# Layer-norm statistics moved from ScalarE to VectorE, and row products moved from VectorE to GpSimd and ScalarE

**Trace summary.** One profiled execution on the slowest core, in us unless ns is written; L12 is line 12 of the kernel. 1 busy time (PEld: TensorE's weight loads), 2 busy tenths in 40 slices (PEclk: granted clock), 3 DMA queues, 4 the chain that ended last, 5 costly groups with the idle time before them and its releaser, 6 DMA issues.

```text
span 224.0 us, 3321 instructions
## 1 busy us (share of the span) xinstructions
PE 216.5 (97%) x1140; PEld 172.0 (77%) x1140; DVE 167.0 (75%) x273; ACT 84.5 (38%) x160; POOL 97.9 (44%) x126
## 2 busy tenths in 40 slices
PE   8899799999999999999999999999999999999995
PEld 6456578677877788887888888888888888888884
DVE  6788999699999934877999999997764852262223
ACT  3289998554436230143136232341243211340000
POOL 8533665605344539991218366553654215000000
PEclk9999999999999999999999999999999999999999
DMA  5899500534300011344453525323206000002222
GB/s 147 303 394 396 223 1 0 97 94 136 70 31 1 3 44 51 97 133 148 106 178 94 148 65 166 92 96 100 89 3 187 0 0 0 3 3 93 94 94 94
DMA packets 15938, 22.81 MB, mean 102 GB/s; under 512 B 2224, under 2 KB 9392, under 8 KB 15792
## 3 DMA queue, kind: packets, MB, share of 16 engines
q1 hardware_dynamic: 15056, 22.18, 31.3%
q10 hardware_dynamic: 864, 0.40, 0.7%
HBM read 15.23 MB, written 7.34 MB: 101 GB/s over the span
## 4 chain that ended last, share of the span: by engine, by line
PE 79%; DVE 10%; DMA 7%; ACT 1%; issue 1%; SPq 1%; POOLq 0%; DVEq 0%
PE bank L901 16%; PE bank L903 16%; PE bank L902 16%; PE bank L1063 13%; PE bank L912 11%; DMA xs<-in_x 4%; PE bank L923 3%; DVE ohL L629 2%; PE bank L979 2%; DMA u_sb<-u_dram 2%; DVE g_scr L667 2%; DVE ohW L633 1%; DVE uh L676 1%; DMA u_dram<-u_col 1%; DVE hT_lo L698 1%
## 5 line engine op out<-in xcount | busy, mean ns | idle before, releaser
L440 POOL TENSOR_TENSOR A<-A,stage 128x296 f16 x33 | 26.2, 793 | 29.3 <-ACT stage L539 25.7
L1063 PE MATMUL bank<-A,h_lo 128*128 128x512 f32 x64 | 25.3, 396 | 0.0
L1063 PE MATMUL bank<-A,h_hi 128*128 128x512 f32 x64 | 25.2, 394 | 0.0
L901 PE MATMUL bank<-V_hi,pT_hi 128*128 128x512 f32 x64 | 25.0, 391 | 0.0
L902 PE MATMUL bank<-V_lo,pT_hi 128*128 128x512 f32 x64 | 24.9, 390 | 0.0
L903 PE MATMUL bank<-V_hi,pT_lo 128*128 128x512 f32 x64 | 24.9, 389 | 0.0
L901 PE MATMUL bank<-hT_hi,GT_hi 128*128 128x512 f32 x64 | 24.9, 389 | 0.0
L902 PE MATMUL bank<-hT_lo,GT_hi 128*128 128x512 f32 x64 | 24.9, 389 | 0.0
L903 PE MATMUL bank<-hT_hi,GT_lo 128*128 128x512 f32 x64 | 24.9, 389 | 0.0
L629 DVE TENSOR_TENSOR ohL<-bank,lo_b 128x1024 bf16<-128x1024 bf16 x33 | 22.5, 681 | 0.9 <-PE bank L923 0.8
L497 ACT ACTIVATE h2f<-xs,nmr,rstd 128x512 f32<-128x512 f32 x8 | 6.5, 816 | 36.6 <-POOL nmr L419 36.6
(11 more groups left out here) (138 smaller groups left out, 499.8 us busy)
## 6 DMA issues: line engine op xcount, KB each, us to landing
turned_dram<-turned SPq DMA_DIRECT2D x32, 128.0 KB, 2.3
pT_f<-turned_dram SPq DMA_DIRECT2D x8, 512.0 KB, 3.3
xs<-in_x SPq DMA_DIRECT2D x4, 512.0 KB, 9.1
out_dram<-o_sb SPq DMA_DIRECT2D x7, 256.0 KB, 2.0
wv_raw<-in_wv SPq DMA_DIRECT2D x1, 1024.0 KB, 12.3
wk_rows<-in_wk SPq DMA_DIRECT2D x1, 1024.0 KB, 13.2
wq_rows<-in_wq SPq DMA_DIRECT2D x1, 1024.0 KB, 12.3
rows_dram<-rows_tn SPq DMA_DIRECT2D x16, 64.0 KB, 1.9
```

The costliest lines, as they stand in the source:

```text
L440: nc.gpsimd.tensor_tensor(part, f(part), stage[q % STAGES][:, :, :], ALU.add).then_inc(added, 1)
L901: mm(out, lhs[0][a], rhs[0][b], start=(first and k == 0), stop=False)
L1063: last = mm(bank[AGG_BANK[n]][:, :], h2[hl][:, h, m * P:(m + 1) * P], A[:, h, half * HALF:(half + 1) * HALF], start=(h == 0 and hl == 0), ...
```

**Starting point.**

- median of 3 runs: 225.2 us
- profiled execution: 225.79 us, span 224.0 us
- PE busy: 216.5 us (97%)
- DVE busy: 167.0 us (75%)
- ACT busy: 84.5 us (38%)
- POOL busy: 97.9 us (44%)
- 20 to 30 us of the span, busy of 10 us: PE 8.49, DVE 9.57, ACT 9.71, POOL 5.09
- 30 to 40 us: PE 10.00, DVE 9.79, ACT 9.03, POOL 6.78
- 50 to 60 us: PE 9.81, DVE 10.00, ACT 4.48, POOL 4.94
- first matmul of the scores (L901): at 81.58 us
- waits of PE after 80 us: none listed
- granted TensorE clock: 1.00 in every stretch

**Task.**

```python
# src, dst: the edge list, sorted by dst
h = jnp.maximum(_layernorm(x, axis=-1), 0.0)        # (x - mean) / sqrt(var + 1e-5)
# layer 0: attention masked by the adjacency
q, k, v = h @ Wq + bq, h @ Wk + bk, h @ Wv + bv
adj = zeros((N, N)).at[src, dst].set(1.0)
a = q @ k.T / sqrt(512)
a = a * adj + (1.0 - adj) * -1e6
x = x + softmax(a, axis=-1) @ v
h = jnp.maximum(_layernorm(x, axis=-1), 0.0)
# layer 1: mean over the neighbours, then a linear map
agg = segment_sum(h[src], dst) / maximum(deg, 1.0)[:, None]
x = x + (h + alpha * (agg @ W.T + b))
```

**Patch.** ScalarE's two passes per row tile (L515, L518) and GpSimd's mean go; VectorE takes mean and variance with `bn_stats` and `bn_aggr` (steps st0 to st7). VectorE's fused product and sum (L707) goes; GpSimd multiplies the row tile by u (steps mul) and ScalarE sums it with a Copy that accumulates (steps dot). The last step of the row term is now after G7 on VectorE (negc). The first four transposes use PSUM banks 6, 2, 6, 3 instead of bank 6 alone. Three loads of edge data become one, and so do those of bq, bk and alpha. The padding of A's rows is 24, not 20, so that the pitch is 1072 words. All four orders are new: ahead of G0 on TensorE stand 5 count batches, not 12, and 3 stand behind G7. Some small tiles (xsum, c_f, bb and others) have other addresses.

```diff
-PAD = 20
+PAD = 24
...
-PE_ORDER = ("Mk0 Mk1 bb c3 M0 c2 M1 T0 c1 M2 c1 T1 c1 M3 c1 T2 c1 T3 c2 G0 G1 c1 G2 G3 c1 V0 c1 V1 c2 V2 c2 V3 c1 V4 V5 c2 "
-            "V6 c2 G4 c3 G5 c2 G6 c2 V7 c2 G7")
-ACT_ORDER = ("sum0 sum1 sq0 k0 k1 sq1 k2 sum2 sum3 k3 M0 rows0 k4 rows1 T0 sq2 sq3 k5 M1 T1 k6 rows2 k7 M2 k8 T2 rows3 M3 k9 "
-             "T3 sum4 sum5 wv0 sq4 k10 sq5 wv1 sum6 sum7 sq6 rows4 sq7 rows5 G0 k11 k12 G1 rows6 G2 k13 k14 rows7 T4 G3 V0 "
-             "V1 k15 k16 V2 k17 k18 k19 T5 V3 T6 V4 k20 k21 T7 k22 k23 V5 k24 V6 G4 k25 k26 G5 k27 k28 G6 k29 k30 V7 k31 G7 "
-             "k32")
-DVE_ORDER = ("o3 bb o4 M0 o2 T0 o1 M1 T1 o2 T2 M2 M3 o1 T3 gsum o1 usum wv0 turn4 wv1 G0 o1 G1 dot0 o2 turn5 G2 o1 dot1 o1 "
-             "turn6 G3 T4 V0 dot2 o1 V1 turn7 dot3 V2 T5 o1 dot4 o1 T6 V3 o2 T7 dot5 V4 o3 dot6 V5 o2 V6 o3 dot7 G4 o1 G5 G6 "
-             "V7 G7")
-POOL_ORDER = ("mean0 add0 norm0 add1 mean1 add2 norm1 add3 add4 add5 add6 add7 mean2 add8 add9 norm2 mean3 norm3 add10 add11 "
-              "add12 add13 add14 add15 add16 add17 add18 add19 add20 add21 add22 add23 add24 add25 add26 add27 add28 add29 "
-              "add30 add31 add32")
+PE_ORDER = ("Mk0 Mk1 c1 bb M0 M1 T0 c1 M2 T1 c1 M3 c1 T2 T3 c1 G0 c1 G1 G2 G3 c1 V0 c1 V1 c2 V2 c1 V3 c2 V4 c2 V5 c2 V6 c2 "
+            "G4 c2 G5 c4 G6 c2 V7 c3 G7 c3")
+ACT_ORDER = ("M0 rows0 k0 T0 rows1 M1 k1 T1 rows2 rows3 M2 M3 wv0 k2 T2 T3 rows4 k3 G0 wv1 k4 rows5 G1 k5 G2 G3 V0 k6 dot0 "
+             "k7 T4 rows6 V1 k8 dot1 k9 k10 rows7 V2 dot2 k11 T5 k12 V3 dot3 V4 k13 k14 T6 k15 V5 dot4 dot5 k16 T7 V6 k17 "
+             "k18 k19 k20 k21 k22 G4 k23 k24 G5 k25 k26 G6 dot6 k27 k28 k29 k30 k31 V7 G7 dot7 k32")
+DVE_ORDER = ("o1 st0 st1 o1 st2 o1 bb M0 o1 st3 st4 o1 T0 T1 o1 M1 st5 M2 M3 T2 T3 turn4 o1 usum gsum wv0 G0 wv1 o1 st6 G1 "
+             "G2 turn5 st7 o2 T4 o2 G3 turn6 o2 V0 o1 turn7 V1 o2 T5 o1 V2 o1 T6 o1 V3 T7 V4 o4 V5 o3 V6 o1 G4 o3 G5 o2 G6 "
+             "V7 G7 negc0")
+POOL_ORDER = ("norm0 norm1 add0 norm2 add1 add2 add3 add4 add5 mul0 mul1 add6 norm3 add7 mul2 add8 mul3 add9 add10 mul4 add11 "
+              "add12 mul5 add13 add14 mul6 add15 add16 add17 add18 add19 add20 add21 add22 add23 mul7 add24 add25 add26 add27 "
+              "add28 add29 add30 add31 add32")
 TURNED = 4
+T_BANK = (6, 2, 6, 3)
...
+        edges_i = place("edges_i", [P, 2 * ET + NB], I32, r_e)
+        src_i, dst_i, mid_i = edges_i[:, 0:ET], edges_i[:, ET:2 * ET], edges_i[:, 2 * ET:]
...
-                    sp.dma_start(mid_i[:, :], mid_d.partition_broadcast(P)).then_inc(ld_mid, 16)
-                    sp.dma_start(src_i[:, :], src_d).then_inc(ld_edges, 16)
...
-            def minus_mean(t):
-                pool.wait_ge(summed, t + 2)
-                nc.gpsimd.tensor_scalar(nmean[:, t:t + 2], xsum[:, t:t + 2], -1.0 / D, None, ALU.mult).then_inc(centred, 2)
-
             def norm0(t):
 
-                pool.wait_ge(squared, t + 2)
+                pool.wait_ge(stats, t + 2)
                 two = slice(t, t + 2)
-                link(nc.gpsimd.tensor_scalar(var_e[:, 0, two], xsq[:, two], 1.0 / D, EPS, ALU.mult, ALU.add))
+                link(nc.gpsimd.tensor_scalar(var_e[:, 0, two], mv[:, two, 1], EPS, None, ALU.add))
                 link(nc.gpsimd.tensor_tensor(rstd[:, 0, two], var_e[:, 0, two], nhalf[:, :], ALU.pow))
-                nc.gpsimd.tensor_tensor(nmr[:, 0, two], nmean[:, two], rstd[:, 0, two], ALU.mult).then_inc(normed, 2)
+                for i in (t, t + 1):
+                    nc.gpsimd.tensor_scalar(nmr[:, 0, i:i + 1], mv[:, i, 0:1], rstd[:, 0, i:i + 1], -1.0, ALU.mult,
+                                            ALU.mult).then_inc(normed, 1)
...
+            def row_product(n):
+
+                pool.wait_ge(relu, n + 1)
+                pool.wait_ge(u_back, 16)
+                if n >= 2:
+                    pool.wait_ge(dots, n - 1)
+                nc.gpsimd.tensor_tensor(uh[n % 2][:, :], h1[:, n, :], u_sb[:, :], ALU.mult).then_inc(products, 1)
...
-            act.dma_start(dst_i[:, :], dst_d).then_inc(ld_edges, 16)
-            act.dma_start(bqk[:, 0, :], bq_d).then_inc(ld_bqk, 16)
-            act.dma_start(bqk[:, 1, :], bk_d).then_inc(ld_bqk, 16)
-            act.dma_start(alpha[:, :], alpha_d.partition_broadcast(P)).then_inc(ld_b, 16)
+            act.dma_start(edges_i[:, :], edges_d).then_inc(ld_edges, 16)
+            act.dma_start(vecs[:, :], vecs_d).then_inc(ld_bqk, 16)
...
-                if step == "sum":
-                    if n % 2 == 0:
-                        act.wait_ge(ld_x[n // 2], 16)
-                    nc.scalar.activation(h1[:, n, :], xs[:, n, :], ACT.Copy, accum_out=xsum[:, n:n + 1]).then_inc(summed, 1)
-                elif step == "sq":
-                    act.wait_ge(centred, n + 1 )
-                    nc.scalar.activation(h1[:, n, :], xs[:, n, :], ACT.Square, bias=nmean[:, n:n + 1],
-                                         accum_out=xsq[:, n:n + 1]).then_inc(squared, 1)
...
+                elif step == "dot":
+                    act.wait_ge(products, n + 1)
+                    nc.scalar.activation(uh[n % 2][:, :], uh[n % 2][:, :], ACT.Copy, accum_out=c_f[:, n:n + 1]).then_inc(dots, 1)
...
-                        act.wait_ge(dots, n + 1)
+                        act.wait_ge(products, n + 1)
...
+                elif step == "st":
+                    stats0(n)
...
-                elif step == "dot":
-
-                    dve.wait_ge(relu, n + 1)
-                    dve.wait_ge(u_back, 16)
-                    if n >= 2:
-                        dve.wait_ge(dots, n - 1)
-                    nc.vector.tensor_tensor_reduce(
-                        out=uh[n % 2][:, :], in0=h1[:, n, :], in1=u_sb[:, :], scale=1.0, scalar=0.0, op0=ALU.mult, op1=ALU.add,
-                        accum_out=c_f[:, n:n + 1]).then_inc(dots, 1)
-                    if n == NT - 1:
-                        dve.wait_ge(dots, NT)
-                        dve.wait_ge(bb_kept, 1)
-                        link(nc.vector.tensor_scalar(negc[:, :], c_f[:, :], bb[:, :], None, ALU.add))
-                        nc.vector.tensor_scalar(negc[:, :], negc[:, :], -1.0, NEG, ALU.mult, ALU.add).then_inc(c_ready, 1)
+                elif step == "negc":
+                    dve.wait_ge(dots, NT)
+                    dve.wait_ge(bb_kept, 1)
+                    link(nc.vector.tensor_scalar(negc[:, :], c_f[:, :], bb[:, :], None, ALU.add))
+                    nc.vector.tensor_scalar(negc[:, :], negc[:, :], -1.0, NEG, ALU.mult, ALU.add).then_inc(c_ready, 1)
...
-                    if n >= 1:
-                        pe.wait_ge(hT_lo, n)
+                    if n == 2:
+                        pe.wait_ge(hT_lo, 1)
+                    if n % 2:
+                        pe.wait_ge(proj_lo, n // 2 + 1)
                     for k in range(KD):
-                        last = nc.tensor.transpose(bank[6][:, k * P:(k + 1) * P], h1[:, n, k * P:(k + 1) * P],
+                        last = nc.tensor.transpose(bank[T_BANK[n]][:, k * P:(k + 1) * P], h1[:, n, k * P:(k + 1) * P],
...
+                    if i in (4, 5):
+                        pe.wait_ge(hT_lo, 2 * (i - 3))
```

More of the change, by code:

```diff
@@ L70, in window @@
     return STEP * u
-assert LEFT <= PAD and SPAN - LEFT <= PAD and NT * SPAN <= 512
+assert PITCH % 16 == 0 and LEFT <= PAD and SPAN - LEFT <= PAD and NT * SPAN <= 512
 assert P * (SPAN // APART + 1) * (WIN // STEP + 1) < EXACT
-PE_ORDER = ("Mk0 Mk1 bb c3 M0 c2 M1 T0 c1 M2 c1 T1 c1 M3 c1 T2 c1 T3 c2 G0 G1 c1 G2 G3 c1 V0 c1 V1 c2 V2 c2 V3 c1 V4 V5 c2 "
-            "V6 c2 G4 c3 G5 c2 G6 c2 V7 c2 G7")
-ACT_ORDER = ("sum0 sum1 sq0 k0 k1 sq1 k2 sum2 sum3 k3 M0 rows0 k4 rows1 T0 sq2 sq3 k5 M1 T1 k6 rows2 k7 M2 k8 T2 rows3 M3 k9 "
-             "T3 sum4 sum5 wv0 sq4 k10 sq5 wv1 sum6 sum7 sq6 rows4 sq7 rows5 G0 k11 k12 G1 rows6 G2 k13 k14 rows7 T4 G3 V0 "
-             "V1 k15 k16 V2 k17 k18 k19 T5 V3 T6 V4 k20 k21 T7 k22 k23 V5 k24 V6 G4 k25 k26 G5 k27 k28 G6 k29 k30 V7 k31 G7 "
-             "k32")
@@ L119, with gnn_kernel @@
 NPROJ = len(PROJ)
-def gnn_kernel(nc, x_d, src_d, dst_d, mid_d, wqT_d, wkT_d, wk_d, wq_d, bqrow_d, bkrow_d, u_d, turned_d, rows_d, wv_d, wT_d, bq_d, bk_d, bv_d, b_d, alpha_d, out_d):
+def gnn_kernel(nc, x_d, edges_d, wqT_d, wkT_d, wk_d, wq_d, bqrow_d, bkrow_d, u_d, turned_d, rows_d, wv_d, wT_d, vecs_d, bv_d, b_d, out_d):
     with ExitStack() as ctx:
@@ L147, in gnn_kernel @@
         r_hT, r_G, r_V = (region(32 * KB) for _ in range(3))
+        at[0] += (-(at[0] + PAD * 4)) % 64
         r_A = region(NT * PITCH * 4)
@@ L208, in gnn_kernel @@
                  for i in range(STAGES)]
-        mid_i, col_i = (place(n, [P, NB], I32, r_W1 + 15 * KB + 512 + 256 * i) for i, n in enumerate(("mid_i", "col_i")))
+        col_i = place("col_i", [P, NB], I32, r_W1 + 15 * KB + 512)
         past_w = place("past_w", [P, 1], F32, r_W1 + 15 * KB + 992)
@@ L223, in gnn_kernel @@
         wt_raw = place("wt_raw", [P, KD, D], F32, r_W1 + 8 * KB)
```

(113 more changed lines are left out.)

**After the run.** New time over old: 1.0083, so slower.

The changed kernel took 226.74 us, the median of 5 runs (226.44 to 227.43), against 225.2 us before. The medians are 0.7% apart; the ratio of the fast runs of the two kernels, which is not that of the medians, is 1.0083, 95% interval 1.0051 to 1.0115. It is slower by 0.8%. The profiled execution took 226.73 us, with a span of 224.7 us.

A forecast was written before the change was run, and what follows sets the result against it. TensorE was taken to set the time, with gains only ahead of the first score matmul: 1.4 us from an earlier G0 plus 0.8 us of later gaps, 225.2 - 2.2 = 223.0 us, range 221.3 to 225.2.

The forecast's parts named there:

- The step that failed: TensorE from the first score matmul (81.58 us): waits for nothing, work ahead unchanged, so only bringing that point forward can pay.
- G0 earlier, less the counts moved behind it: TensorE before the scores: G0 starts at about 24.9, not 28.36; seven count batches behind it cost 2.0 us; 1.4 us gained.
- The later gaps: TensorE behind G0: gaps of 0.37 and 0.43 us, laid to VectorE's wait for u, and smaller waits go; 0.8 us net.
- The late row term: negc, behind G7 on VectorE: should stay hidden, since the first score tiles take over 5 us.
- The rival that was named: VectorE, full from 50 to 60 us, delays G and V; TensorE waits 0.4 us for eight banks; 226.5 us; slower: 0.12.

**Why the prediction was wrong.**

The forecast was 223.0 us, faster by 1%, with 221.3 to 225.2 as the range. The measured time was 226.74 us, 0.8% slower. Two things lie in these 3.7 us: some 1.6 us of slower matmuls that the forecast had no term for, and a forecast gain of 2.2 us that never came.

**The main cause.** The change slowed matmuls that it doesn't touch, by moving tiles. The line `at[0] += (-(at[0] + PAD * 4)) % 64`, which puts the rows of A at a multiple of 64 bytes, shifted M, wv, pT and wt by 32 bytes. Their starts, divided by 256 bytes, then no longer leave the same rest as those of hT, V and agT, with which they are multiplied. Such matmuls started every 0.2333 us, not every 0.2270. That costs the 192 matmuls of the attention 192 x 0.0061 = 1.2 us, the output 84 x 0.0061 = 0.5 us, and the projections about 0.7 us (46.0 us of projection work between G0 and the scores, 45.3 in the same order with matching tiles; worked out from starts). The aggregation gives 128 x 0.0019 = 0.2 us of it back. That makes 2.2 us, where the medians with and without the line differ by 1.65 us, in two sets of runs; the half us between is open. With that line alone removed the changed kernel took 225.09 us, 1.0017 (0.9981 to 1.0053) of the kernel before; with the line in place it was 1.0083. The old order with only a 32-byte gap behind A took 227.43 us, 1.0104. And with hT, GT and V moved by 32 bytes, so that all tiles leave the same rest again, the changed kernel took 225.24 us though the slow tiles had stayed where they were.

**The step that failed.** The prediction said that TensorE's work ahead of the scores stays the same, and that, as TensorE waits for nothing behind their start, bringing that start forward is all that can change the time. The amount of work is the same and the start did come forward, by 1.36 us. But the pace of the work isn't the same, on either side of that point: behind it the changed kernel took 2.1 us longer. The whole diff showed the reason (PAD, PITCH and the line for A), and the prediction didn't look at it as something that moves other tiles.

**G0 earlier, less the counts moved behind it: right in kind, too large.** The step said that G0 would start 3.5 us earlier and that seven count batches behind it would take 2.0 us back, 1.4 us gained. With the rests equal in both (all tiles of the old kernel moved by 32 bytes; hT, GT and V of the changed one), G0 started at 27.60 us in the old order and at 24.63 in the new, 3.0 us earlier, and the counts between G0 and the scores took 7.0 and 9.2 us, 2.2 us back: 0.8 us gained. Part of the difference is the profiled execution of the kernel before, with 225.79 us and G0 at 28.36. Most later runs of it lay near 224.7 us.

**The later gaps: wrong.** The step said that TensorE's gaps behind G0, of 0.37 us ahead of 40.60 and 0.43 ahead of 47.79, came while VectorE waited for u, and that 0.8 us of such gaps would go. The trace of the kernel before has that wait between the two, from 42.2 to 43.9 us:

```profile
43.86 0.69 DVE L707 CUSTOM_DVE_ANT_0 uh<-h,u_sb 128x512 f32<-128x512 f32 x1 [1.69 <-DMA u_sb<-u_dram]
```

So it can't have made the first gap, and whether it made the second wasn't tried. In the pair with equal rests the waits for the low parts of G did go (0.7 us in two pieces in the old order), but others took their place: 0.9 us for ScalarE's copies of the counts out of PSUM, in three pieces, and 0.3 us for a one-hot tile that VectorE made late. In sum the idle time between G0 and the scores was 1.0 us in the old order and 1.3 us in the new. Three of the deferred count batches stand where TensorE waits for a buffer.

**The late row term: nearly right.** The step said that it would stay hidden. There was a wait of 0.3 to 0.4 us for the first low part of the transposed P. In a kernel with the row term moved earlier the wait was gone, and the time changed by less than the runs' spread (226.61 against 226.98 us).

**What the order is worth.** In the pair with equal rests the scores started at 80.35 us, not 80.65, which is 0.3 us gained; from there to the end it was 143.0 us, not 142.4, 0.6 us lost. The new order is therefore worth nothing: 223.3 us of span against 223.1. The two ratios that bear on it, 1.0017 (0.9981 to 1.0053) and 1.0039 (1.0006 to 1.0072), show no gain either, and the second would allow a small loss. The starts in the two timelines show where the 0.6 us went: from the last score matmul to the first one of the attention 0.73 us, not 0.31, with the wait above in it; 0.1 us behind the first score matmul; and the aggregation's matmuls 0.0007 us slower each, 128 x 0.0007 = 0.1 us. A and h2 stand otherwise to each other in these two kernels; that this is the reason is argued, not shown.

**The rival that was named** was a VectorE too full to keep up, eight waits of 0.4 us and 226.5 us. The time came out near it by luck, as its mechanism did not occur: all waits of TensorE over the span were 3.9 us in the changed kernel, against 4.7 us before.

**What to carry to other kernels.**

Where tiles are placed by hand, a new pitch, a pad or an alignment moves every tile behind it, and the pace of a matmul can depend on that: compare the distance between the starts of matmuls of each kind before and after, also in stages that the diff doesn't touch. For matmuls like these (fp32, 128x512, a weight load each) keep both operands at the same rest within 256 bytes, and move tiles by multiples of 256; other types and widths were not tried. Before gaps of a few tenths of a us are added up from one profiled execution, look at how far that execution lies from the median; here the one of before was 0.6 us above its own median and 1 us above the later ones.

**What the runs showed of the hardware.**

- A 128x512 fp32 matmul with its weight load started every 0.2266 to 0.2274 us in the scores, the attention and the output where moving and stationary tile left the same rest within 256 bytes. In the attention it started every 0.2326 to 0.2334 us where the rests differed by 32, 64 or 128 bytes. It holds with either one as the shifted tile: pT is stationary; and wt, the moved one of the output, gave 0.2333 us at differences of 32 and 128 bytes.
- At a difference of 64 bytes the rule has exceptions, which are open. The output's matmuls took 0.2333 us in the old kernel with 64 bytes behind A, and 0.229 in the changed kernel with 32. The projections of V, in which wv is moved, took 0.2297 and 0.2298 us from start to start inside a term in these two, where those with M took 0.233; with equal rests the two kinds took 0.2284 and 0.2281 in the kernel before.
- The aggregation leans the same way, less clearly. Its moving tile is A, whose 8 rows left no rest equal to that of h2 in the kernel before (0.2328 us), two equal ones of eight in the changed kernel (0.2316 us), and none in the changed kernel with the line for A removed (0.2335 us). By rows, the matmuls of the two equal ones in the changed kernel, rows 2 and 6, took 0.2296 us on average and the others 0.2322, so that the equal ones are faster and yet not at 0.2267.
- The Trainium skill, SBUF — State Buffer, in "A bandwidth-pool intuition that's wrong (but worth ruling out)", lists a second independent read port for weight loads beside the moving operand's. The time here depended on the two tiles' relative place, 0.2331 us against 0.2270, which suggests that in this case the two reads aren't without effect on each other; the measurement decides. What in the memory causes it is open.
- The Trainium skill, TensorE: Matmul & The Clock Gate, in "Wait — 56ns, not 53.3ns?", has 215.7 ns from start to start for a warm matmul of N = 512. No kind of matmul of 512 columns here came below 0.2266 us on average, at a granted clock of 1.00; no run shows why.
- In some runs the clock fell to its lower level for a moment. In the profiled execution of the changed kernel with 32 bytes behind A, which took 229.09 us against its median of 226.98, TensorE was busy 0.81 of 2 us ahead of G0 and was then granted 0.50, that is 1.2 GHz. Columns: busy us of PE, PEld, DVE, ACT, POOL, each with its number of instructions, then the granted clock, the DMA share and GB/s:

```profile
22.00:24.00 2.00, 1.45 (x17) 1.00 (x15) 1.97 (x6) 2.00 (x5) 0.00 (x0) 1.00 0.93 375
24.00:26.00 2.00, 0.81 (x9) 0.73 (x10) 2.00 (x4) 1.80 (x4) 1.57 (x5) 0.88 0.17 65
26.00:28.00 2.00, 2.00 (x6) 1.52 (x6) 2.00 (x5) 0.53 (x2) 1.53 (x3) 0.50 0.03 8
```

  Its first four matmuls of G0 took 2.05 us, where they took 1.17 in the changed kernel. The changed kernel itself had a granted clock of 0.999 or more in all five runs, so this is no part of the measured loss. But such runs came more often with the new order: a mean clock of 0.991 or 0.992 stands in 9 of the 45 runs of the changed kernel and its variants, and in 2 of the 63 runs beside them of the kernel before and its variants. The cause of the difference is open.
- One of GpSimd's products of 128x512 took 1.29 us, where VectorE had done product and sum in 0.68.
